# The last norm's mean from row sums in a 257th column, a third load slot, and identity products paced by the mixing

### What does this kernel compute?

```
x = x + tanh(g_xattn[0]) * grouped_attention(layernorm(x), ctx)      # 16 heads, 4 key heads
x = x + tanh(g_ffn[0])   * stream_mixing(layernorm(x))               # 50 Sinkhorn iterations
x = x + tanh(g_xattn[1]) * single_head_attention(layernorm(x), ctx)  # attended = softmax(scores) @ ctx
x = x + tanh(g_ffn[1])   * gated_ffn(layernorm(x))                   # down(silu(gate) * up), inner width 1376

layernorm(x) = (x - mean(x)) / sqrt(var(x) + 1e-5)
stream_mixing: H = sinkhorn(logits); mixed[i] = sum_j H[i, j] * stream[j]; plus a branch product
```

### Which lines change?

Three parts. The raw pieces get a third slot, which lies in the place of context rows that are loaded afterwards; all twelve pieces are split before GpSimd's share of the mixing, and five tiles of context rows are loaded early in place of eight. Each context row gets its sum in an extra column (by ScalarE's accumulator, four tiles by VectorE), so that the weighing product of the first half has 257 columns and gives the attended row's mean; the last norm takes its mean from there, half by half, and the first block of the inner products takes the halves in that order, without the six identity products. Behind the Sinkhorn loop, fourteen identity products in one go become one behind each of the twelve mixing instructions and two more.

```
-STAGE_SLOTS = 2
-EARLY_ROWS = 8
+STAGE_SLOTS = 3
+EARLY_ROWS = 5
...
-WARM_START, WARM_LOOP, WARM_MIX, WARM_NORM, WARM_BETWEEN = 6, 22, 14, 6, 4
+WARM_START, WARM_LOOP, WARM_MIX, WARM_BETWEEN = 6, 22, 2, 4
...
-        rows = s.context_rows = sb("rows", [128, NF, D])
+        rows = s.context_rows = sb("rows", [128, NF, 1 + D])
+        raw = sb("raw", [128, 2 * CTX])
+        s.slots = [raw[:, 0:CTX], raw[:, CTX:2 * CTX], rows[:, :, :].rearrange("p f d -> p (f d)")[:, EARLY_ROWS * (1 + D):EARLY_ROWS * (1 + D) + CTX]]
...
             for i in range(STAGE_SLOTS, LATE_PIECE):
-                if i == NK + 4:
+                sp.wait_ge(piece_lo, i - STAGE_SLOTS + 1)
+                s.stage(sp, i)
+                if i == LATE_PIECE - 1:
+                    sp.wait_ge(piece_lo, DOWN_PIECE)
                     full = CTX // 128
...
             for i in range(len(PIECES)):
-                if i == DOWN_PIECE - STAGE_SLOTS:
+                if i == DOWN_PIECE:
                     pool.wait_ge(sunk, 1)
...
+            def sum_row(t):
+                n = FT[t][1]
+                tile = rows[0:n, t, 1:1 + D]
+                nc.scalar.activation(tile, tile, ACT.Copy, accum_out=rows[0:n, t, 0:1]).then_inc(row_sums_ready, 1)
-            for i in range(DOWN_PIECE - STAGE_SLOTS):
+            for i in range(DOWN_PIECE):
                 high_piece(i)
+                if i >= DOWN_PIECE - EARLY_ROWS:
+                    act.wait_ge(s.early_rows_in, 16)
+                    sum_row(i - DOWN_PIECE + EARLY_ROWS)
...
+                if i == NK:
+                    act.wait_ge(base_chain, 8)
+                    nc.scalar.activation(base_sum, x_streams[:, 0:STREAMS - 1, :], ACT.Copy).then_inc(base_held, 1)
...
-            for i in range(DOWN_PIECE - STAGE_SLOTS, DOWN_PIECE):
-                high_piece(i)
+            act.wait_ge(s.rows_in, 32)
+            for t in range(SUMMED_BY_DVE.stop, NF):
+                sum_row(t)
...
+            dve.wait_ge(s.rows_in, 32)
+            summed = slice(SUMMED_BY_DVE.start, SUMMED_BY_DVE.stop)
+            nc.vector.tensor_reduce(rows[:, summed, 0], rows[:, summed, 1:], AX.X, ALU.add).then_inc(row_sums_ready, 1)
             highest_of_bank(0)
...
+            s.count(nc.vector.tensor_scalar(mean_gain[:, :], gain[:, :], 1.0 / D, None, ALU.mult))
...
+                if h == 0:
+                    dve.wait_ge(s.chain, s.links)
+                    s.link(dve, nc.vector.scalar_tensor_tensor(out=mean[:, :], in0=ps[0:T, bank, 0:1], scalar=mean_gain[:, 0:1], in1=s.mv[:, 0:1], op0=ALU.mult, op1=ALU.add))
...
             for h, bank in enumerate(WEIGHED[1][1]):
+                half = slice(h * HALF, (h + 1) * HALF)
                 dve.wait_ge(weighed, h + 3)
-                s.add_half(dve, h, ps[0:T, bank, 0:HALF], gain[:, 1:2])
-            s.centre_halves(dve, 3, 2, ff_scale_ready)
+                dve.wait_ge(s.chain, s.links)
+                if h == 0:
+                    s.count(nc.vector.scalar_tensor_tensor(out=mean[:, :], in0=ps[0:T, bank, 0:1], scalar=mean_gain[:, 1:2], in1=mean[:, :], op0=ALU.mult, op1=ALU.add))
+                s.link(dve, nc.vector.scalar_tensor_tensor(out=s.x[:, half], in0=attended(bank, h), scalar=gain[:, 1:2], in1=s.x[:, half], op0=ALU.mult, op1=ALU.add))
+                nc.vector.tensor_scalar(s.xn[:, half], s.x[:, half], mean[:, :], None, ALU.subtract).then_inc(s.rows_ready, 1)
+                if h == 0:
+                    s.count(nc.vector.bn_stats(s.stats[:, 0, :], s.x[:, half]))
+            low_rows(0)
+            s.count(nc.vector.bn_stats(s.stats[:, 1, :], s.x[:, HALF:D]))
+            low_rows(1)
+            s.aggregate(dve)
...
             pe.wait_ge(sunk, 1)
+            for count in range(1, STREAMS * (STREAMS - 1) + 1):
+                pe.wait_ge(mixed, count)
+                s.keep_clock(pe, ROW_BANK, 1)
             s.keep_clock(pe, ROW_BANK, WARM_MIX)
...
-            pe.wait_ge(s.rows_in, 48)
+            pe.wait_ge(row_sums_ready, NF - len(SUMMED_BY_DVE) + 1)
...
+                        if (part, h, t) == (1, 1, NF - 1):
+                            s.turn_half(pe, 3, 0, ATTENDED_BANKS[0])
+                        columns = slice(0, HALF + 1) if h == 0 else slice(HALF + 1, D + 1)
...
-            s.keep_clock(pe, TURN_BANKS[2], WARM_NORM)
-            s.turn_halves(pe, 3, ATTENDED_BANKS)
+            def first_inner():
+                n = FB[0][1]
+                networks = ((gate_hi, gate_lo, GATE_BANKS[0], gate_done), (up_hi, up_lo, UP_BANKS[0], up_done))
+                for half in range(2):
+                    pe.wait_ge(x_hi_ready, half + 1)
+                    for k in (2 * half, 2 * half + 1):
+                        for high, low, bank, _ in networks:
+                            pe.matmul(ps[0:T, bank, 0:n], x_hi[:, k, :], high[:, k, 0:n], start=k == 0, stop=False)
+                            pe.matmul(ps[0:T, bank, 0:n], x_hi[:, k, :], low[:, k, 0:n], start=False, stop=False)
+                        if k == 0:
+                            s.turn_half(pe, 3, 1, ATTENDED_BANKS[1])
+                    pe.wait_ge(x_lo_ready, half + 1)
+                    for high, low, bank, done in networks:
+                        for k in (2 * half, 2 * half + 1):
+                            mm = pe.matmul(ps[0:T, bank, 0:n], x_lo[:, k, :], high[:, k, 0:n], start=False, stop=k == NK - 1)
+                        if half:
+                            mm.then_inc(done, 1)
```

More of the change, by code:

```diff
@@ L117 @@
 PIECES = [("context", k) for k in range(NK)] + [(kind, k) for k in range(NK) for kind in ("gate", "up")] + [("down", i) for i in range((NFC + 1) // 2)]
-STAGE_SLOTS = 2
-EARLY_ROWS = 8
+STAGE_SLOTS = 3
+EARLY_ROWS = 5
 DOWN_PIECE = PIECES.index(("down", 0))
-LATE_PIECE = DOWN_PIECE + STAGE_SLOTS
+STAGED_DOWN = 2
+LATE_PIECE = DOWN_PIECE + STAGED_DOWN
+SUMMED_BY_DVE = range(EARLY_ROWS, EARLY_ROWS + 4)
 DVE_PIECES = tuple(range(DOWN_PIECE, DOWN_PIECE + 4))
@@ L163, in __init__ @@
         self.var_ready, self.root_ready, self.rows_ready = self.sem("var_ready"), self.sem("root_ready"), self.sem("rows_ready")
-        self.w1_in, self.rows_in = self.sem("w1_in"), self.sem("rows_in")
+        self.w1_in, self.rows_in, self.early_rows_in = self.sem("w1_in"), self.sem("rows_in"), self.sem("early_rows_in")
         self.rows_turned, self.xT_ready = self.sem("rows_turned"), self.sem("xT_ready")
@@ L250, in turn_halves, with turn_half @@
         for h, bank in enumerate(banks):
[L251 to L255, removed]
+            self.turn_half(pe, i, h, bank)
+    def turn_half(self, pe, i, h, bank):
+        pe.wait_ge(self.rows_ready, 2 * i - 2 + h + 1)
+        for k in range(2):
+            at = (2 * h + k) * 128
+            mm = pe.transpose(self.ps[:, bank, k * T:(k + 1) * T], self.xn[:, at:at + 128], self.ident[0:T, 0:T])
+        mm.then_inc(self.rows_turned, 1)
     def turned_half(self, bank):
@@ L260, in stage @@
     def stage(self, sp, i):
-        slot = self.raw[:, i % STAGE_SLOTS * CTX:(i % STAGE_SLOTS + 1) * CTX]
+        slot = self.slots[i % STAGE_SLOTS]
         kind, k = PIECES[i]
@@ L471, in sync @@
                 s.stage(sp, i)
-            sp.dma_start(s.context_rows[:, 0:EARLY_ROWS, :], a["ctx"][0:EARLY_ROWS * 128, :].rearrange("(f p) d -> p f d", p=128)).then_inc(s.rows_in, 16)
+            sp.dma_start(s.context_rows[:, 0:EARLY_ROWS, 1:], a["ctx"][0:EARLY_ROWS * 128, :].rearrange("(f p) d -> p f d", p=128)).then_inc(s.early_rows_in, 16)
             sp.wait_ge(small_in, 48)
@@ L971, in later_stages @@
         late_at = CTX + NF * T
-        work = sb("work", [128, max(3 * NK * D, late_at + (NFC - 2 * STAGE_SLOTS) * D)])
+        work = sb("work", [128, max(3 * NK * D, late_at + (NFC - 2 * STAGED_DOWN) * D)])
         gate_hi, gate_lo, up_lo = (sb(n, [128, NK, FF], F32R) for n in ("gate_hi", "gate_lo", "up_lo"))
-        rows = s.context_rows = sb("rows", [128, NF, D])
-        raw = s.raw = sb("raw", [128, STAGE_SLOTS * CTX])
+        rows = s.context_rows = sb("rows", [128, NF, 1 + D])
+        raw = sb("raw", [128, 2 * CTX])
+        s.slots = [raw[:, 0:CTX], raw[:, CTX:2 * CTX], rows[:, :, :].rearrange("p f d -> p (f d)")[:, EARLY_ROWS * (1 + D):EARLY_ROWS * (1 + D) + CTX]]
         xT = sb("xT", [128, NK, T])
@@ L1016, in later_stages @@
         tops, shares, bias, gain = (sb(n, [T, 2]) for n in ("tops", "shares", "bias", "gain"))
+        mean, mean_gain = sb("mean", [T, 1]), sb("mean_gain", [T, 2])
         qbk_held, tops_ready, shares_ready = (sem(n) for n in ("qbk_held", "tops_ready", "shares_ready"))
@@ L1020, in later_stages @@
         hT_hi, hT_lo = ([w[:, c, 0:BANK // 128 * T].rearrange("p (i t) -> p i t", t=T) for c in range(NFB)] for w in (gate_hi, up_hi))
-        small_in, late_in, dve_piece_lo, sunk, pool_mixed, ff_scale_ready = (
-            sem(n) for n in ("small_in", "late_in", "dve_piece_lo", "sunk", "pool_mixed", "ff_scale_ready"))
```

(72 more changed lines are left out.)

### Where does the old version spend its time?

One profiled execution on the slowest core, in us unless ns is written; L12 is line 12 of the kernel. 1 busy time (PEld: TensorE's weight loads), 2 busy tenths in 40 slices (PEclk: granted clock), 3 DMA queues, 4 the chain that ended last, 5 costly groups with the idle time before them and its releaser, 6 DMA issues.

```text
span 278.5 us, 3891 instructions; the slowest of 8 cores (275.6 to 278.5 us)
## 1 busy us (share of the span) xinstructions
PE 239.3 (86%) x1354; PEld 206.8 (74%) x1354; DVE 174.3 (63%) x528; ACT 136.4 (49%) x261; POOL 121.4 (44%) x75
## 2 busy tenths in 40 slices
PE   7899999999999999999999899910008699999995
PEld 6898999997989998988896666610008697766795
DVE  2787335634689684883544688888888833882221
ACT  4799555263287685785984350043325134623120
POOL 8207553367037343462441049866676509005000
PEclk9999999999999999999999999985557979999999
DMA  6995340009300000000499300335485407500001
GB/s 141 294 321 161 113 127 1 0 16 318 120 0 2 0 0 2 1 0 2 134 302 265 119 1 2 107 111 198 137 292 157 146 2 239 165 0 2 0 2 29
DMA packets 10203, 28.08 MB, mean 101 GB/s; under 512 B 1432, under 2 KB 4832, under 8 KB 9800
## 3 DMA queue, kind: packets, MB, share of 16 engines
q1 hardware_dynamic: 10184, 27.83, 32.3%
HBM read 27.62 MB, written 0.20 MB: 100 GB/s over the span
## 4 chain that ended last, share of the span: by engine, by line
PE 61%; POOL 11%; DMA 10%; DVE 6%; ACT 6%; SPq 3%; issue 2%; POOLq 0%; DVEq 0%; ACTq 0%
PE ps L140 11%; PE ps L142 10%; PE ps L141 10%; DMA t_raw<-in_wuT 5%; PE ps L1540 4%; PE ps L860 4%; POOL t_halves L1155 3%; POOL t_up_lo L1155 3%; PE ps L919 3%; PE ps L916 3%; PE ps L917 3%; DMA gates<-in_gates 3%; DMA t_raw<-in_ctxT 2%; PE ps L1506 2%; PE ps L1553 2%
## 5 line engine op out<-in xcount | busy, mean ns | idle before, releaser
L522 POOL TENSOR_TENSOR a_early<-a_p,a_early 128x400 fp32r<-128x400 f32 x29 | 33.3, 1149 | 46.9 <-ACT a_early L632 46.8
L701 DVE TENSOR_REDUCE a_maxima<-ps 100x1 f32<-100x384 f32 (+1 forms) x64 | 34.7, 556 | 10.5 <-PE ps L860 9.5
L279 PE MATMUL ps<-ident 128*128 128x128 f32 x104 | 15.4, 316 | 29.1 <-DVE t_col_factors L1351 27.5
L279 PEld LDWEIGHTS ps<-ident 128*128 128x128 f32 x104 | 14.7, 227 | 29.5 <-DVE t_col_factors L1351 27.6
L641 ACT ACTIVATE a_p<-ps 128x400 f32<-128x400 f32 (+1 forms) x52 | 26.2, 503 | 15.9 <-PE ps L142 15.4
L632 ACT ACTIVATE a_early<-a_p 128x400 fp32r<-128x400 f32 (+1 forms) x52 | 27.5, 531 | 0.0
L501 POOL TENSOR_TENSOR a_wq_lo<-a_raw,a_wq_hi 128x1536 fp32r<-128x1536 f32 x4 | 14.0, 3504 | 28.6 <-ACT a_wq_hi L593 28.6
L860 PE MATMUL ps<-a_k_hi,a_q_hi 96*100 96x384 f32 (+1 forms) x64 | 22.3, 350 | 0.6 <-DVE a_maxima L701 0.5
L685 DVE TENSOR_TENSOR a_k_lo<-ps,a_k_hi 96x384 fp32r<-96x384 f32 (+3 forms) x24 | 13.4, 559 | 12.4 <-ACT a_k_hi L558 12.1
L140 PE MATMUL ps<-a_wkv_hi,a_early 128*128 128x384 f32 (+2 forms) x58 | 20.2, 349 | 0.0
L722 DVE TENSOR_TENSOR a_early<-a_p,a_early 128x400 fp32r<-128x400 f32 (+1 forms) x23 | 13.6, 590 | 10.4 <-ACT a_early L632 10.1
(11 more groups left out here) (295 smaller groups left out, 650.2 us busy)
## 6 DMA issues: line engine op xcount, KB each, us to landing
a_raw<-in_wqT SPq DMA_DIRECT2D x4, 768.0 KB, 7.3
a_raw<-in_woT SPq DMA_DIRECT2D x1, 3072.0 KB, 12.5
t_raw<-in_ctxT SPq DMA_DIRECT2D x4, 722.0 KB, 8.3
t_raw<-in_wgT SPq DMA_DIRECT2D x4, 688.0 KB, 4.0
t_raw<-in_wuT SPq DMA_DIRECT2D x4, 688.0 KB, 4.2
t_rows<-in_ctx SPq DMA_DIRECT2D x1, 2048.0 KB
a_raw<-in_ctxT SPq DMA_DIRECT2D x8, 192.0 KB, 6.4
t_work<-in_wdT SPq DMA_DIRECT2D x1, 1536.0 KB, 9.0
```

The costliest lines, as they stand in the source:

```text
L279: pe.matmul(self.ps[:, bank, 0:128], self.ident[:, :], self.ident[:, :], start=True, stop=True)
L522: nc.gpsimd.tensor_tensor(low, of, high.bitcast(F32), ALU.subtract).then_inc(p_lo_ready, 1)
L701: nc.vector.tensor_reduce(maxima[:, i * G + g, c:c + 1], ps[0:T, turn_bank(use), 0:CHUNKS[c][1]], AX.X, ALU.max).then_inc(rough_max, 1)
```

### How long did it take before?

| | before |
|---|---|
| median of three runs | 280.19 us |
| profiled execution, its own time | 280.31 us |
| its span | 278.5 us |
| busy TensorE / VectorE / ScalarE / GpSimd | 239.3 / 174.3 / 136.4 / 121.4 us |
| one low half of a gate piece on GpSimd | 3104 ns |
| a ScalarE copy to the high half (six pieces, two shapes) | 1286 ns |
| landing of a gate / up piece | 4.0 / 4.2 us |

### Faster or slower?

Faster: a run takes 0.77% less time than it did.

The kernel after took 278.19 us (median of five runs, 277.92 to 278.71) against 280.19 us before: 2.0 us less by the medians; the ratio over the runs is 0.9923 with a 95% interval of 0.9897 to 0.9949 (1.4 to 2.9 us). Timed once more beside the kernel before, in other runs, the ratio was 0.9904 (0.9873 to 0.9936).

What follows compares the result with a forecast made beforehand. Two stretches were taken to matter: mixing to second norm (GpSimd's lateness, TensorE's clock) and the last norm. Savings 0.6 + 1.2 + 1.3 = 3.1 us off 280.19 gave 277.1 us, range 275.8 to 279.0.

Steps and rivals of the forecast that it cites:

- The last norm: Before the inner products: first half goes ahead with the mean from the 257th column, start 1.7 us sooner; 1.3 us saved.
- The clock: Behind the second norm: identity products and an earlier norm cut TensorE's 2.09 us gap, clock likely stays up; 1.2 us saved.
- GpSimd's lateness: Stream mixing ahead of the second norm: third slot lets GpSimd start its share at once, VectorE sets the end; 0.6 us saved.
- The rival: Weight splitting before mixing: three loads at once are slower, GpSimd finishes late, 282 us; chance of over 0.2% slower 0.09.
- the sum: Whole kernel: savings of 0.6, 1.2 and 1.3 us add to 3.1 us off 280.19 us.

### Why was the prediction right in direction and range, and too large in size?

The main cause of the measured 2.0 us is the last norm, which got shorter by 1.6 us on every core. With its part alone in the kernel, the time was 0.7% lower, some 2.0 us (1.2 to 2.8 us), and the mean span of the eight cores 1.64 us (277.48 to 275.84 us). The stretch from the first weighing product to the last output addition was 36.4 us on all cores but one (36.7 us), where it had been 38.0 us on every core.

- *The last norm, forecast at 1.3 us: right mechanism, a little too small.* The step was that with the mean known from the row sums the first half goes ahead and the inner products start 1.7 us sooner, of which a later transposition takes 0.3 us (these two figures make 1.4 us, not 1.3). It gave 1.6 to 1.7 us on every core: the inner products start 1.9 us sooner after the first weighing product (14.02 to 12.16 us on the slowest cores), and 0.2 us is given back in the stretch behind (23.99 to 24.21 us). VectorE's extra operations delay the first half's update by 0.5 us (9.72 to 10.25 us after the first weighing product), where 0.4 us was forecast. The forecast put the gain down to the first half going ahead under the last weighing products, and that is the smaller part: with both halves turned after the weighing, as before, but with the mean from the row sums, 1.4 us was still saved. The row sums cost nothing where they were placed, as forecast: from the query to the first weighing product it was 9.2 us on every core before and after.
- *The clock, forecast at 1.2 us: borne out on some cores only.* The step was that TensorE's granted clock falls after an idle gap of 2.09 us ahead of the second norm's transposition, and stays up when identity products paced by the mixing shorten the gap to 1.1 us. On core 3, the profiled one, the low clock cost 1.6 us of the 2.3 us by which the stretch from the Sinkhorn loop's end to the query is now shorter (12.3 to 10.0 us); the rest was GpSimd's. The gap shrank to 0.57 us on the slowest core, and no core's clock dropped. But before, only three of eight cores ran at 0.50 there, those with the longest gaps (1.42, 1.68 and 2.09 us); the five others, with gaps of 0.62 to 1.19 us, had nothing to gain from it. With the identity products in one go again, three cores dropped; paced, none did in the traces of four kernels. That pacing keeps the clock up is shown; that it does so by the shorter gap is not, as one paced core kept it over a gap of 2.07 us. The Trainium skill, page "TensorE: Matmul & The Clock Gate", section "What's actually happening", describes a clock gate with a half-rate state of 1.2 GHz and a full one of 2.4 GHz; the trace agrees, with windows at 0.50 and at 1.00.
- *GpSimd's lateness, forecast at 0.6 us: also true of some cores only.* The step was that GpSimd's share of the mixing ended 0.57 us after VectorE's, and that a third load slot brings it in time. Before, it delayed the transposition by 0.65 us on core 3, 0.26 us on core 5 and 0.18 us on core 6, and not on the others. It can be more: with two slots and the other parts of the change, VectorE waited 1.5 us for it on one core, because GpSimd had begun a 3.1 us subtraction 1.05 us before the loop ended. The rival, that three loads at once make GpSimd late, did not come about: on every core it began its share as soon as the loop ended, on the slowest after a wait of 3.63 us.
- *The step that failed is the sum,* 0.6 + 1.2 + 1.3 = 3.1 us off the time. It took the slowest core of one execution for all cores. Core 3 itself gained more than the sum said: 2.3 us behind the loop and 1.6 us in the last norm. But the time is that of the slowest core, and when core 3 was mended, others were next: before, core 0, which had neither trouble, already ended at 277.0 us against core 3's 278.5 us. After, the slowest was core 5, whose first attention ended late: GpSimd's first product behind it started at 165.34 us, against 163.47 us on core 3 before. The three differences make up the change of the longest span: 1.9 us later, 2.3 us and 1.6 us shorter, 278.5 to 276.5 us. That late start is not tied to the third slot, as one core of a kernel with two slots started that product at 166.0 us; what sets it was not looked into. So two terms worth 1.8 us on one core counted for less in the time: with the last norm undone and the rest kept, 1.1 us (0.4 to 1.8 us) and 0.7 us on the mean core.

What stays open: how the time's share behind the loop divides between the slot and the pacing, since the intervals of the kernels that lack one or the other overlap (on the mean core they were 1.8 and 2.0 us under before, and the whole change 2.1 us); and whether the whole change is worth 2.0 us or the 2.7 us measured when it was timed again.

### What carries over to other kernels?

Before adding up savings on a kernel of several cores, read each term on all cores: what only the slowest core of one execution shows is worth, in that execution, at most its distance to the next one, while a stretch equally long on every core comes off the time in full. When a normalization stands behind a product, its mean can ride along as one more column: here that took statistics, aggregation and one half's centring, transposition and copy off the chain, for 0.5 us of small operations. It also handed the chain to VectorE, so the weight splitting just ahead of the norm is what to try next. Products that only keep the clock are better tied to the event that they bridge than issued as a fixed count: as a fixed count their end moved by up to 1 us from core to core, and ten of 24 cores dropped, against none of 40 when paced.

### What did the runs show of the hardware?

The identity products' end varied with when the clock rose: released 6.2 us ahead of the start of the loop's last product on every core, 36 of them ended 3.62 to 4.62 us after it before. Over the 64 cores of the eight executions traced, ten of the twelve whose gap was longer than 1.3 us fell to 0.50, after TensorE was busy again (core 2 before: the transposition at 221.2 us, the windows at 1.00 until 223 us and at 0.50 from 224 us), and none of the 52 with a gap of 1.19 us or less. The length of the gap does not decide alone: one core with 2.07 us and one with 1.37 us kept the full clock. One drop cost 1.6 us here. An undisturbed core repeats to 0.1 us in these stretches, while GpSimd's first product behind the first attention starts up to 3.0 us apart on the cores of one execution (163.0 to 166.0 us in a kernel with two slots; 162.9 to 165.3 us after).
